# Graph layer and LSTM on one core: rank matmuls in four PSUM banks, numbers of thirty of forty chunks made behind the first ten chunks, constants signalled apart

## The diff under test

Five things are changed. The tile numbers get a semaphore of their own (`load_tile_numbers`), and ACT and DVE wait for the constants alone. The rank matmuls go through banks 0 to 3 in turn instead of 0 and 1, and wait for the reduction four half chunks back instead of two; since banks 2 and 3 held the sums of the tile table, DVE takes that table ahead of the ranks and PE waits for it. The numbers made from the ranks (`numbers_of`) are made for the first ten chunks ahead of `build`, and for the other thirty behind the first portion's last `copy_records`. Of the four `spread_blocks` and `rows_of_blocks` the first stays where it was, ahead of or between the first builds, and the other three go behind the first portion, with their PE matmuls (`blocks_of`) behind the last `support`. Two scratch views are moved in `big_a`.

```diff
...
         pos_i, slot_i, line_i, grp_i = (at(flat_a, 7296 + i * EC, EP, EC, dt=i32) for i in range(4))
-        from_b, row_b = (at(flat_a, 11136 + i * SIDE * GRP * BB, P, SIDE, GRP, BB) for i in range(2))
+        from_b, row_b = (at(flat_a, 2048 + i * SIDE * GRP * BB, P, SIDE, GRP, BB) for i in range(2))
         pack_i, low_i = (at(flat_a, 7296 + i * TMAX, P, TMAX, dt=i32) for i in range(2))
...
         load_c = sem("load_constants")
+        load_t = sem("load_tile_numbers")
         load_s = sem("load_sources")
...
         table_s = sem("tile_blocks_summed")
+        table_t = sem("tile_blocks_taken")
         rank_p = sem("ranks_in_psum")
...
             load_edges_of(dst_sb, "dst", load_e)
-            sp.dma_start(tile_iota, A["tile_iota"][0:TMAX].partition_broadcast(NB)).then_inc(load_c, 16)
+            sp.dma_start(tile_iota, A["tile_iota"][0:TMAX].partition_broadcast(NB)).then_inc(load_t, 16)
             sp.wait_ge(zeroed, 1)
...
 
-            act.wait_ge(load_c, 32)
+            act.wait_ge(load_c, 16)
             nc.scalar.copy(place_iota[:, 0:LEAD, :], iota[:, SEGL - LEAD:SEGL].rearrange("p (s o) -> p s o", o=1)
...
             link(V.scalar_tensor_tensor(bk, slot_of, -float(SEGL), src_sb, ALU.mult, ALU.add))
-            dve.wait_ge(load_c, 32)
+            dve.wait_ge(load_c, 16)
             V.tensor_scalar(band[:], iota[:, 0:2 * CHUNKS], float(CHUNKS - 1), None, ALU.is_equal)
...
             link(V.tensor_copy(ends_col[:], bank[3][0:NB, 0:2]))
+            dve.wait_ge(load_t, 16)
             for p in range(2):
...
 
+            dve.wait_ge(table_s, 1)
+            V.tensor_scalar(table_f[0:1, 0:512], bank[2][0:1, 0:512], float(SEGL - LEAD), float(D), ALU.add, ALU.mult)
+            link(V.tensor_scalar(table_f[0:1, 512:TILES], bank[3][0:1, 0:TILES - 512], float(SEGL - LEAD), float(D),
+                                 ALU.add, ALU.mult))
+            V.tensor_copy(table[:], table_f).then_inc(table_t, 1)
+
             posf2 = [posf, part_f]
...
                 V.tensor_reduce(posf2[y][:, k * CC:(k + 1) * CC],
-                                bank[y][0:EP, 0:hb].rearrange("p (b c) -> p c b", c=CC), AX.X, ALU.max
+                                bank[2 * (k % 2) + y][0:EP, 0:hb].rearrange("p (b c) -> p c b", c=CC), AX.X, ALU.max
                                 ).then_inc(rank_t, 1)
...
             dve.wait_ge(rank_t, 2 * CHUNKS)
-            link(V.tensor_tensor(posf, posf, part_f, ALU.max))
-
-            dve.wait_ge(table_s, 1)
-            V.tensor_scalar(table_f[0:1, 0:512], bank[2][0:1, 0:512], float(SEGL - LEAD), float(D), ALU.add, ALU.mult)
-            link(V.tensor_scalar(table_f[0:1, 512:TILES], bank[3][0:1, 0:TILES - 512], float(SEGL - LEAD), float(D),
-                                 ALU.add, ALU.mult))
-            V.tensor_copy(table[:], table_f)
-
-            link(V.tensor_scalar(pos_i, posf, -float(RANKED), None, ALU.add))
-            V.tensor_scalar(slot_i, pos_i, 5, P - 1, ALU.arith_shift_right, ALU.bitwise_and)
-            V.tensor_scalar(line_i, pos_i, BLK - 1, None, ALU.bitwise_and)
-            link(V.tensor_scalar(grp_i, pos_i, 12, None, ALU.arith_shift_right))
-            V.tensor_copy(quad[:, :, 2, :], columns(slot_i))
-            link(V.scalar_tensor_tensor(quad[:, :, 3, :], columns(grp_i), float(BLK), columns(line_i), ALU.mult, ALU.add))
+
+            def numbers_of(first, end):
+                a, b = first * CC, end * CC
+                link(V.tensor_tensor(posf[:, a:b], posf[:, a:b], part_f[:, a:b], ALU.max))
+                link(V.tensor_scalar(pos_i[:, a:b], posf[:, a:b], -float(RANKED), None, ALU.add))
+                V.tensor_scalar(slot_i[:, a:b], pos_i[:, a:b], 5, P - 1, ALU.arith_shift_right, ALU.bitwise_and)
+                V.tensor_scalar(line_i[:, a:b], pos_i[:, a:b], BLK - 1, None, ALU.bitwise_and)
+                link(V.tensor_scalar(grp_i[:, a:b], pos_i[:, a:b], 12, None, ALU.arith_shift_right))
+                V.tensor_copy(quad[:, first:end, 2, :], columns(slot_i[:, a:b]))
+                link(V.scalar_tensor_tensor(quad[:, first:end, 3, :], columns(grp_i[:, a:b]), float(BLK),
+                                            columns(line_i[:, a:b]), ALU.mult, ALU.add))
 
             firsts = ident[0:CHUNKS, 0:CHUNKS].rearrange("p (m e) -> p m e", e=2)[:, :, 0:1]
-            for m in range(0, SUPERS, SIDE):
+
+            def spread_blocks(i):
+                m = i * SIDE
                 V.tensor_tensor(
...
 
+            spread_blocks(0)
+            numbers_of(0, PORTIONS[0])
 
...
                 build(k, k)
-                rows_of_blocks(k)
+            rows_of_blocks(0)
             for m in range(M0):
...
                     build(2 * m + 3, 1)
-                if m + 2 < SUPERS // SIDE:
-                    rows_of_blocks(m + 2)
+            for i in range(1, SUPERS // SIDE):
+                spread_blocks(i)
+            numbers_of(PORTIONS[0], CHUNKS)
+            for i in range(1, SUPERS // SIDE):
+                rows_of_blocks(i)
 
...
                 for y in range(2):
-                    if k >= 1:
-                        pe.wait_ge(rank_t, 2 * k + y - 1)
-                    mm(bank[y][0:EP, 0:hb], rank_b[0:ROWS, 0:EP], m[:, y * hb:(y + 1) * hb],
+                    if k >= 2:
+                        pe.wait_ge(rank_t, 2 * k + y - 3)
+                    mm(bank[2 * (k % 2) + y][0:EP, 0:hb], rank_b[0:ROWS, 0:EP], m[:, y * hb:(y + 1) * hb],
                        start=True, stop=True).then_inc(rank_p, 1)
...
 
+            pe.wait_ge(table_t, 1)
             pe.wait_ge(digits, 16 * 2 * len(HOMES))
...
                 support(t)
-            for i in range(2):
-                blocks_of(i)
+            blocks_of(0)
 
...
                 permute(k, k % 2, k // 2 + 1, k // 2 % 2)
-                if 1 <= k < SUPERS // SIDE - 1:
-                    blocks_of(k + 1)
                 for n in range(BESIDE):
...
                 support(t)
+            for i in range(1, SUPERS // SIDE):
+                blocks_of(i)
 
```

## The program it belongs to

```python
x = x + gnn(layernorm(x), (src, dst), edge_weight, W, b)
x = x + lstm_block(layernorm(x)[None], ...)[0]

def gnn(input, edge_index, edge_attr, W, b):   # 6250 nodes, 100000 edges, width 256
    support = input @ W.T + b
    row, col = edge_index
    return segment_sum(support[col] * edge_attr[:, None], row, 6250)
```

## Where the time went without the edit

| what | value |
|---|---|
| time, median of 3 runs | 1784.27 us (1783.11 to 1784.93) |
| the profiled execution's own time, and its span | 1785.26 us, 1783.3 us |
| busy: PE, DVE, POOL, ACT | 1466.9, 1356.6, 1146.5, 536.6 us |
| rank stage, 72 to 140 us: DVE busy, PE busy, granted TensorE clock | 48.51 us, 55.30 us, 0.74 |
| same stage, 84.20 to 87.20 us (ranks alone): granted clock | 0.96 |
| same stage, 87.20 to 89.80 us (last ranks of a group and a `support`): granted clock | 0.50 |
| 140 to 150 us (eight `support` in a row): granted clock | 1.00 |
| first ten chunks, 152 to 234 us: DVE busy, PE busy | 81.48 us, 68.82 us |
| 234 to 265 us: DVE busy | 10.43 us |
| last load of portion 0's records issued, first instruction of its unpacking, first gather | 251.10, 256.04, 259.15 us |
| table of tiles (three DVE instructions) | 141.97 to 143.93 us |

### Its profile

The page is one execution under the profiler, slowest core; times in us unless marked ns, Lnnn a source line. Parts: engine busy times, 40 slices in busy tenths (PEclk is TensorE's granted clock), DMA queues, the critical chain, the costliest instruction groups (busy, mean ns, idle before and its releaser), DMA issues.

```text
span 1783.3 us, 35598 instructions
## 1 busy us (share of the span) xinstructions
PE 1466.9 (82%) x9417; PEld 1239.3 (69%) x9417; DVE 1356.6 (76%) x4056; ACT 536.6 (30%) x1838; POOL 1146.5 (64%) x1235
## 2 busy tenths in 40 slices
PE   5587858777877868898888888889888888999992
PEld 2346847666666624777777777777777777899992
DVE  7879959999999945777777777777777754566666
ACT  0112110000000000333333333333333356666661
POOL 0311667777777757777777777777777720577773
PEclk9778978999999956999999999999999999999996
DMA  8100133333333323444444444444444433333334
GB/s 219 27 24 23 38 114 98 89 90 93 92 90 89 85 81 106 140 138 140 139 141 139 139 139 138 139 140 138 138 141 138 143 127 117 110 112 117 117 105 145
DMA packets 71672, 202.35 MB, mean 113 GB/s; under 512 B 22769, under 2 KB 25030, under 8 KB 70757
## 3 DMA queue, kind: packets, MB, share of 16 engines
q0 software_dynamic: 48048, 116.84, 24.2%
q1 hardware_dynamic: 23584, 85.04, 14.4%
HBM read 160.49 MB, written 41.17 MB: 113 GB/s over the span
## 4 chain that ended last, share of the span: by engine, by line
PE 33%; POOL 21%; DVE 21%; issue 16%; ACT 3%; DVEq 2%; DMA 2%; SPq 0%; POOLq 0%; ACTq 0%
POOL big_a L527 21%; PE bank L1583 11%; PE bank L1503 7%; PE bank L1533 6%; PE bank L1557 5%; DVE big_a L977 4%; PE bank L1576 3%; DVE big_c L1040 1%; DVE big_a L973 1%; DVE big_c L1165 1%; DVE big_c L1170 1%; ACT big_c L678 1%; DVE big_b L1046 1%; DVE listed L917 1%; DVEq L1049 1%
## 5 line engine op out<-in xcount | busy, mean ns | idle before, releaser
L527 POOL DMA_INDIRECT big_a<-support_scratch,stg_g x636 | 607.8, 956 | 207.4 <-issue 192.5
L1557 PE MATMUL bank<-big_a,big_c 128*125 128x256 f32 x1272 | 413.8, 416 | 86.2 <-issue 49.1
L1583 PEld LDWEIGHTS bank<-big_c 128*128 128x128 f32 x3648 | 446.1, 191 | 46.0 <-issue 35.5
L1583 PE MATMUL bank<-big_c 128*128 128x125 f32 x3648 | 456.6, 277 | 24.7 <-DVE big_c L1170 24.7
L1046 DVE TENSOR_TENSOR big_b<-big_b,bank 125x256 f32 x881 | 367.5, 417 | 80.4 <-PE bank L1557 72.1
L1040 DVE TENSOR_SCALAR big_c<-consts_sb,listed 128x125 f32<-128x125 f32 x881 | 320.3, 364 | 73.5 <-PE bank L1557 66.1
L1557 PEld LDWEIGHTS bank<-big_a,big_c 128*125 128x125 f32 x1272 | 201.4, 196 | 174.0 <-DVE big_c L1040 110.2
L500 POOL DMA_INDIRECT big_a<-support_scratch,stg_g x245 | 233.9, 955 | 83.6 <-issue 69.5
L1576 PEld LDWEIGHTS bank<-xt,w_ih 128*128 128x128 f32 x1600 | 210.8, 192 | 11.9 <-ACT xt L581 1.0
L1533 PE MATMUL bank<-big_a,big_c 128*125 128x256 f32 x490 | 147.3, 436 | 82.8 <-DVE big_b L1046 73.4
L1576 PE MATMUL bank<-xt,w_ih 128*128 128x125 f32 x1600 | 211.0, 275 | 0.8 <-ACT xt L581 0.8
(11 more groups left out here) (238 smaller groups left out, 1702.4 us busy)
## 6 DMA issues: line engine op xcount, KB each, us to landing
big_c<-gate_input_scratch SPq DMA_DIRECT2D x64, 508.0 KB, 3.3
gate_input_scratch<-pr SPq DMA_DIRECT2D x50, 508.0 KB
big_a<-support_scratch,stg_g POOLq DMA_INDIRECT x881, 2.8
support_scratch<-pr SPq DMA_DIRECT2D x12, 448.0 KB
big_b<-in_x SPq DMA_DIRECT2D x2, 1904.0 KB
out<-big_a SPq DMA_DIRECT2D x2, 1456.0 KB
big_b<-in_x SPq DMA_DIRECT2D x1, 1792.0 KB
out<-big_a SPq DMA_DIRECT2D x1, 1344.0 KB
```

The costliest lines, as they stand in the source:

```text
L527: pool.indirect_dma_start(out=ring[:, s, :], out_offset=None, in_=sup_d, in_offset=bass.IndirectOffsetOnAxis(ap=stg_g[:, q, n:n + 1], axis ...
L1557: mm(bank[4 + s % PSR][0:SEGS, 0:D], oneh[:, s % HOTS, 0:SEGS], ring[:, s, :], start=True, stop=True).then_inc(prod, 1)
L1583: return mm(bank[b + x][:, c * SEGS:(c + 1) * SEGS], w_hh[:, k, g:g + P], h_s[:, q, k, :], start=False, stop=True, skip_group_check=True)
```

## On the chip

Run time went down by 1.7%.

The changed kernel takes 1755.37 us (median of 4 runs, 1752.73 to 1756.70) against 1784.01 us (4 runs): ratio 0.9834, 95% interval 0.9821 to 0.9847, so 28.6 us less. Its profiled execution has a span of 1754.9 us against 1783.3.

A forecast was written before the change was run, and what follows sets the result against it. Up to the first gather at 259.15 us the kernel was taken as one chain, mostly through DVE. Savings 3.5 + 16 - 0.8 + 6.6 + 6.8 - 0.6 = 31.5 us gave 1753 us, range 1746 to 1765.

The forecast's parts named there:

- the rank stage: 80 rank reductions: four filled banks cut DVE's idle at the ten `support` blocks; 53 us instead of 69, 16 saved.
- PE's wait for the table: Start of the ranks: PE waits for the tile table, now taken ahead of them; costs 0.8 us.
- The constants: Kernel start: ACT waits for constants alone, usable at about 6.5 us instead of 9.97; 3.5 us saved.
- Numbers of the first ten chunks: Last rank to first build, 11.8 us: table moves ahead, numbers and one spread take some 3.2; 6.6 us saved.
- Block rows out of the stage of builds: First portion's builds, paced by DVE: three block-row calls of 2.2 us each leave the stage; 6.8 us saved.
- The tail: Last records to unpacking: 14 us of moved DVE work mostly fits idle time; 0 to 1 us on path, 0.6 counted.
- Everything behind the first gather: All work after the first gather at 259.15 us starts from there, so its shift should reach the end.

## Looking back

### Why the prediction came out right in its time, and where two of its steps missed

The forecast was 1753 us, from a sum of 31.5 us; measured were 1755.37 us, 29.7 us at the first gather. Two steps were off by 5 us each, in opposite directions: that they cancelled, and the total came within 2.4 us, is luck.

**The main cause: the rank stage, in which TensorE held its upper clock and four banks covered what was left of the gap.** The 80 reductions went from 68.97 to 48.00 us, 21.0 us less; the prediction had 16. With only the banks undone in the changed kernel, the reductions took 63.9 us and the kernel 1772.71 us, 17.5 us more. The prediction reasoned that four filled banks instead of two cover 2.4 us of the 3.1 us from the last rank ahead of a `support` block to the next one behind it, at a clock that would be partly the lower one, and allowed some 5 us for that. That was the mis-sized term: with four banks the clock over the stage was 0.97, and no gap was left behind the first group (0.97 us there). The two parts can be told apart. With two banks and PE made to do 60 of its 80 rank matmuls twice, the granted clock was 0.97 instead of 0.82. The gaps, of which six in ten had been 1.74 to 1.86 us, became 0.61 us, all but the first, and the reductions took 55.6 us. So 8.2 of the 15.9 us between two banks and four came with the clock, and 7.6 with the banks' depth at that clock; four banks at the lower clock weren't run. The remaining 5.1 us between the 69.0 of the kernel before and the 63.9 of two banks in the changed one go with the clock too, but only by the two traces, not by a run of their own: before, it stood at 0.74 and all ten gaps were 1.72 to 1.86 us; in that run it stood at 0.82 and three of the ten gaps were short. What put PE at the upper level for some groups there and for none before wasn't tried.

The section "HAM oscillation — how this bites in real kernels" of the Trainium skill's page "TensorE: Matmul & The Clock Gate" describes a loop in which waits leave PE idle, the clock falls, and the next batch of matmuls runs cold, again and again. The trace of the kernel before agrees: over six ranks in a row, each with 0.16 to 0.45 us of idle PE ahead of it, the granted clock was 0.96, over the `support` that followed (87.20 to 89.80 us) 0.50, and so in group after group. The four matmuls of a `support` took 1.91 us there and 1.03 us in the changed kernel, behind its first group. Here it was not a wait for data but a wait for a free bank that left PE idle:

```profile
84.79 0.42 PE L1477 MATMUL bank<-big_a,rank_b 127*125 127x500 bf16 x1 [0.16 <-DVE w_ih L917]
...
87.65 1.91 PE L1448 MATMUL bank<-w_gnn,xt 128*125 128x256 f32 x4
```

That such waits alone decide the level isn't shown: with two banks, groups with the same waits ran at either level.

**PE's wait for the table.** 0.8 us were forecast; DVE idled 0.77 us between the end of the table and the first reduction. Right.

**The constants.** 3.5 us were forecast from an estimated landing at 6.5 us; they were usable at 6.91, and 3.07 us were saved. Right, a little large.

**Numbers of the first ten chunks.** 6.6 us were forecast, from a remainder of 3.2 us ahead of the first build. That remainder was 4.29 us, which leaves 7.50 less the 1.77 us of the table that moved ahead, 5.7 us. Casts and shifts over 200 columns took 0.68 to 0.73 us where another of the same size took 0.25, while POOL was adding: an overlap again, by the timeline; no run alters it alone.

**Block rows out of the stage of builds: the step that failed.** With three calls of block rows moved behind the stage from the first build to the last copy of records, 6.8 us were forecast (by the prediction's 2.2 us a call it would be 6.6), since DVE paces it; it became 1.9 us shorter. DVE does pace it, and the block rows' absence was worth 7.0 us. But DVE's builds now meet POOL's bias additions four times instead of once, at 1.6 to 1.75 us a time, and three more meetings cost 5.1 us. The prediction took the builds' times as fixed. With the block rows put back between the builds, and nothing else but the spreads they need, the stage grew by only 1.9 us, and the kernel by 1.1 (medians) to 3.0 us (ratios). With POOL's additions of the last 24 blocks cut to one column, the stage fell from 84.2 to 79.0 us, which is the three meetings with those blocks' additions, at 1.74 us each. POOL's side shows it as well: four additions took 4.50 us beside the block rows and 10.91 us beside a build.

"SBUF — State Buffer", section "Who interferes with whom", of the Trainium skill states that a VectorE instruction with two SBUF inputs contends with a GpSimd instruction that reads SBUF, and that one with at most one SBUF input does not (outside some modes). By that rule, the builds (both inputs in SBUF) suffer and the three long instructions of the block rows (at most one input in SBUF) don't. The trace agrees: a build's instructions took 1.83, 3.34 and 3.34 us beside POOL's additions and 1.48, 2.81 and 2.81 without, the block rows 0.67 to 0.68 us beside them; their short last instruction, both inputs in SBUF, took 0.63 us beside them and 0.17 without. The page also says that the other side "fully blocks"; beside the builds, DVE's instructions grew by 0.35 to 0.53 us and POOL's by 1.6 us on average, which fits both sides waiting for each other in turn. With the additions cut to one column, four of them still took 6.23 us beside a build, at 0.19 us each alone, and the build 1.49, 2.82 and 2.82.

**The tail.** 0.6 us on the path were forecast for 14 us of work moved behind the last records; it was 1.23: the way from the last copy of records to the unpacking took 18.44 us instead of 17.21. DVE, which used to idle 10.04 us there, began its small constants at 225.38 without a wait and the unpacking at 226.34. One shift over 600 columns took 4.64 us (timeline of the changed kernel, POOL and DVE):

```profile
212.10 4.68 POOL L482 TENSOR_TENSOR pr<-pr,b_gnn 125x256 f32<-125x256 f32 x6
212.49 4.64 DVE L941 TENSOR_SCALAR big_a<-big_a 125x600 int32<-125x600 int32 x1
```

It began behind the start of six additions of POOL and ended 0.35 us behind their end; with POOL's additions cut to one column it took 0.48 us, and the way from the last copy to the unpacking 15.47:

```profile
205.57 0.48 DVE L942 TENSOR_SCALAR big_a<-big_a 125x600 int32<-125x600 int32 x1
```

Right in kind, short by an overlap with POOL once more, though this shift has one input and not two.

**Everything behind the first gather** was taken to be carried along unchanged. It took 1525.45 us against 1524.15. Right, within 1.3 us.

### What to carry to other kernels

Where a consumer idles at each interruption of its producer, read the gap at both levels of TensorE's clock before sizing it: the ten gaps here were about 1.8 us each at the lower level and 0.61 at the upper, and the stage got 21.0 us shorter when they were closed. Whether a longer gap in turn holds the clock down wasn't shown. Before you take work out of one engine's queue to shorten a stage, look at what it had been standing beside; the work moved away here had kept VectorE's builds and GpSimd's additions from running at the same time, and 4.9 of the 6.8 us forecast for it didn't come. A sum that comes out right is no sign that its terms are.

### What the runs showed that I had not expected

- Work added to PE made the kernel faster: 60 rank matmuls done twice, in two banks, took the granted clock from 0.82 to 0.97 and the kernel from 1772.71 to 1764.45 us.
- The same wait of the same code came in two sizes in one execution, 0.61 to 0.62 and 1.74 to 1.86 us; the four `support` matmuls ahead of it took 1.03 us with the short one and 1.89 with a long one.
- When DVE's two-input instructions met POOL's additions, the loss wasn't shared evenly: POOL's four went from 4.50 to 10.91 us, DVE's three from 7.1 to 8.5 us. Making the additions short freed DVE but not POOL: four additions of one column took 6.23 us beside a build.
- A single integer shift of DVE over 125 x 600 took 4.64 us beside six of POOL's additions, as long as all six, and POOL lost nothing by it (0.78 us an addition); with the additions cut short it took 0.48 us.
